# Four query blocks of the third layer computed in turned form, two more output blocks split, and a sixth area for high parts

### What does this kernel compute?

```python
def _L3_xattn_ref(latents, context, Wq, Wk, Wv, Wo):       # latents = layernorm(x)
    HIDDEN, N_HEADS, HEAD_DIM, N_KV_HEADS, N_GROUPS = 512, 32, 128, 4, 8
    b, q_len, _ = latents.shape; kv_len = q_len + context.shape[1]
    hidden_states = jnp.concatenate([context, latents], axis=1)
    q = (latents @ Wq).reshape(b, q_len, N_KV_HEADS, N_GROUPS, HEAD_DIM)
    k = (hidden_states @ Wk).reshape(b, kv_len, N_KV_HEADS, HEAD_DIM)
    v = (hidden_states @ Wv).reshape(b, kv_len, N_KV_HEADS, HEAD_DIM)
    scores = jnp.einsum('bqhgd,bkhd->bhgqk', q, k) / math.sqrt(HEAD_DIM)
    attn = jax.nn.softmax(scores.astype(jnp.float32), axis=-1)
    out = jnp.einsum('bhgqk,bkhd->bqhgd', attn, v).reshape(b, q_len, N_HEADS * HEAD_DIM)
    return out @ Wo
```

### What was edited?

Query blocks 0 to 3 of L3 are made by 16 matmuls of 128x128 with the weights stationary, so the result is already turned; ScalarE copies it, and VectorE no longer touches it. The factor 1/std is spread once to the partitions by four small matmuls and applied as the scale of the exponentials, which become two instructions of 128x256 for these groups. Output blocks 2 and 3 are split. The table of steps for L3 is written anew: steps 0, 1 and 2 have two blocks each, step 3 none, and o3 to o7 stand in steps 5 to 9. A sixth area for high parts lies over the keys and values of layer 2. Eight matmuls on zeros stand ahead of the first block of layer 0.

```diff
-FIRST_ZEROS, MORE_ZEROS = 8, 2
+FIRST_ZEROS, MORE_ZEROS, ZEROS_AHEAD = 8, 2, 8
 HALVED = 1
 PLAIN_QUERIES = 4
-SPLIT_OUTPUTS = {"L1": (), "L2": (0, 1, 4, 5, 6), "L3": (0, 1, 4, 5, 6, 7)}
+SPLIT_OUTPUTS = {"L1": (), "L2": (0, 1, 4, 5, 6), "L3": (0, 1, 2, 3, 4, 5, 6, 7)}
+DIRECT = [("L3", "q", g_) for g_ in range(PLAIN_QUERIES)]
...
-            ("L2", 8): named("L3", "kctx"), ("L2", 9): named("L3", "vctx"), ("L3", 8): named("L3", "o7"), ("L3", 9): [("F3", "base")]}
-for lay_ in ("L2", "L3"):
-    for i_, names_ in enumerate((("q4", "o0"), ("q5",), ("o1",), ("q6",), ("q7",), ("o4",), ("o5",), ("o6",))):
-        SPLIT_AT[lay_, i_] = named(lay_, *names_)
+            ("L2", 8): named("L3", "kctx"), ("L2", 9): named("L3", "vctx"), ("L3", 10): [("F3", "base")]}
+for i_, names_ in enumerate((("q4", "o0"), ("q5",), ("o1",), ("q6",), ("q7",), ("o4",), ("o5",), ("o6",))):
+    SPLIT_AT["L2", i_] = named("L2", *names_)
+for i_, names_ in enumerate((("q4", "o0"), ("q5", "o1"), ("q6", "o2"), (), ("q7",), ("o3",), ("o4",), ("o5",), ("o6",), ("o7",))):
+    SPLIT_AT["L3", i_] = named("L3", *names_)
...
+        own_ = block_[0] in ("L3", "F3") and block_[1] in ("q", "o", "base")
+        free_ = [k_ for k_ in range(HIGH_L1 if late_ else HIGH + own_)]
...
-TURNS += [("x", 5), ("L3", "k", "ctx"), ("x", 6), ("L3", "q", 0), ("L3", "k", "x")] + [("L3", "q", g_) for g_ in range(1, GROUPS)] + [("x", 7)]
+TURNS += [("x", 5), ("L3", "k", "ctx"), ("x", 6), ("L3", "k", "x")] + [("L3", "q", g_) for g_ in range(PLAIN_QUERIES, GROUPS)] + [("x", 7)]
...
+        with nc.sbuf_tensor("w_high5", [P, BLOCK], F32R) as sixth_high:
+            high.append(sixth_high)
+        kT.append(sb("kT1", NKV))
+        v.append(sb("v1", NKV))
...
+                if (use[0], "q", use[1]) in DIRECT:
+                    act.wait_ge(scales_ready, 1)
+                    for b in range(BPC):
+                        of_b = s_sb[:, b * 2 * P:(b + 1) * 2 * P]
+                        ins = nc.scalar.activation(of_b, of_b, ACT.Exp, scale=row_scales[:, b:b + 1])
+                    ins.then_inc(s_exp, 1)
+                    return
...
+                    k_ = DENSE.index((use[0], "q", use[1]))
+                    act.wait_ge(dense_full, k_ + 1)
+                    nc.scalar.activation(qT[n % 2][:, :].rearrange("p (b h r) -> p h b r", b=BPC, h=GH),
+                                         dense_bank[k_ % 2][:, :].rearrange("p (h b r) -> p h b r", h=GH, b=BPC), ACT.Copy)\
+                        .then_inc(dense_free[k_ % 2], 1)
+                    return
...
-                        if i in (GROUPS + 1, GROUPS + 2):
-                            high_half(at("L3", "v", "ctx") if lay == "L2" else at("F3", "base"), i - GROUPS - 1)
+                        if lay == "L2" and i in (GROUPS + 1, GROUPS + 2):
+                            high_half(at("L3", "v", "ctx"), i - GROUPS - 1)
+                        if lay == "L3" and i == GROUPS + 1:
+                            high_w(at("L3", "o", GROUPS - 1))
+                        if lay == "L3" and i > GROUPS + 1:
+                            high_half(at("F3", "base"), i - GROUPS - 2)
                         continue
                     if 0 <= i - LAG_O and i < GROUPS:
                         copy_o((lay, i - LAG_O))
                     if lay == "L1" and i == LAG_Q:
                         copy_queries((lay, 0))
-                    if lay == "L3" and i == 0:
-                        copy_queries((lay, 0))
-                        turned_keys("L3", "x")
+                    if lay == "L3":
+                        if i == 0:
+                            copy_queries((lay, 0))
+                            act.wait_ge(scales_full, 1)
+                            nc.scalar.activation(row_scales[:, :], pt_bank[:, 0:BPC], ACT.Copy, scale=float(HD) ** -0.5).then_inc(scales_ready, 1)
+                            turned_keys("L3", "x")
+                        for n in split_in(lay, i):
+                            high_w(n)
+                        if i >= LAG_P:
+                            copy_probs((lay, i - LAG_P), width)
+                        if i >= LAG_S:
+                            exp_scores((lay, i - LAG_S), width, scale)
+                        if i:
+                            copy_queries((lay, i))
+                        continue
...
-                    if i < GROUPS:
+                    if i < GROUPS and (lay, "q", i) not in DIRECT:
...
+            def direct_queries(use, phase, between):
+
+                n, m = at(*use), DENSE.index(use)
+                w, dst = by_chunk(ring[n % RING][:, :]), bank_free(use)
+                pe.wait_ge(loaded[n % RING], 16 * slot_loads(n))
+                plain_of(phase)(0)
+                plain_of(phase)(2)
+                for h in range(GH):
+                    for c in range(KC):
+                        ins = nc.tensor.matmul(dst[:, h * P:(h + 1) * P], w[:, c, h * HD:(h + 1) * HD], x32[:, c * P:(c + 1) * P],
+                                               start=c == 0, stop=c == KC - 1)
+                    if h in between:
+                        between[h]()
+                ins.then_inc(dense_full, 1)
+
+            def spread_scales():
+
+                pe.wait_ge(root_x, 7)
+                for b in range(BPC):
+                    for h in range(2):
+                        ins = nc.tensor.matmul(pt_bank[h * S:(h + 1) * S, b:b + 1], identity[:, b * S:(b + 1) * S], rstd, start=True, stop=True)
+                ins.then_inc(scales_full, 1)
...
+            for _ in range(ZEROS_AHEAD):
+                nc.tensor.matmul(k_bank, xT[0][:, 0, :], xT[0].rearrange("p c r -> p (c r)"), start=True, stop=True)
...
-                        inside = {2 if wide else 0: attention_parts} if i >= LAG_S else {}
-                        if i < PLAIN_QUERIES:
+                        inside = {(1 if i < PLAIN_QUERIES else 2) if wide else 0: attention_parts} if i >= LAG_S else {}
+                        if (lay, "q", i) in DIRECT:
+                            direct_queries((lay, "q", i), phase, inside)
+                        elif i < PLAIN_QUERIES:
                             dense_x((lay, "q", i), phase, inside)
                         else:
                             dense((lay, "q", i), x_rows, phase if i == PLAIN_QUERIES and not wide else None, inside)
                     if wide and i == 0:
 
+                        spread_scales()
                         dense_kept("k", phase)
-                        turn_rows(("L3", "q", 0))
                         dense_kept("v")
                         turn_rows(("L3", "k", "x"))
                     if lay == "L2" and i == 0:
                         turn_rows(("L2", "k", 1))
-                    if (1 if wide else 0) <= i - LAG_Q < GROUPS:
+                    if (PLAIN_QUERIES if wide else 0) <= i - LAG_Q < GROUPS:
```

More of the change, by code:

```diff
@@ L128, in high_slots @@
         late_ = block_ in (("L2", "k", 0), ("L2", "k", 1)) or block_[0] == "L1"
-        free_ = [k_ for k_ in range(HIGH_L1 if late_ else HIGH)]
+        own_ = block_[0] in ("L3", "F3") and block_[1] in ("q", "o", "base")
+        free_ = [k_ for k_ in range(HIGH_L1 if late_ else HIGH + own_)]
         slots.append(min(free_, key=lambda k_: last.get(k_, -1)))
@@ L220, in build @@
         squares, bk_row = rope_b, rope_a[:, :]
-        kT = [sb(f"kT{i}", NKV) for i in range(2)]
-        v = [sb(f"v{i}", NKV) for i in range(2)]
+        kT, v = [sb("kT0", NKV)], [sb("v0", NKV)]
+        with nc.sbuf_tensor("w_high5", [P, BLOCK], F32R) as sixth_high:
+            high.append(sixth_high)
+        kT.append(sb("kT1", NKV))
+        v.append(sb("v1", NKV))
         qT = [sb(f"qT{i}", GH * P) for i in range(2)]
@@ L238, in build @@
         half_stats = sb("half_stats", 12)
+        row_scales = sb("row_scales", BPC)
         idx8 = sb("idx8", 8, U32)
@@ L285, in build @@
         sum_half, x_half_added, x_most_added, out_stored_b = sem("sum_half"), sem("x_half_added"), sem("x_most_added"), sem("out_stored_b")
+        scales_full, scales_ready = sem("row_scales_full"), sem("row_scales_ready")
         gate_in, gate_out = sem("gate_in"), sem("gate_out")
@@ L448, in high_half @@
                     act.wait_ge(x_added, nth(SUMS, "L1"))
+                if j == 0 and HIGH_SLOTS[m] >= HIGH:
+                    act.wait_ge(*scored(last_group("L2")))
+                    act.wait_ge(o_full, nth(OUTS, last_group("L2")))
                 half = HALVES[j]
@@ L655, in attend @@
                         exp_scores((lay, i - LAG_S), width, scale)
-                        copy_queries((lay, i - LAG_Q))
+                        if (lay, "q", i - LAG_Q) not in DIRECT:
+                            copy_queries((lay, i - LAG_Q))
                         copy_probs((lay, i - LAG_P), width)
@@ L1435, in scores @@
                         keys = "x" if wide else 0 if g < GROUPS // 2 else 1
```

(9 more changed lines are left out.)

### What did one profiled run look like?

One profiled execution on the slowest core, in us unless ns is written; L12 is line 12 of the kernel. 1 busy time (PEld: TensorE's weight loads), 2 busy tenths in 40 slices (PEclk: granted clock), 3 DMA queues, 4 the chain that ended last, 5 costly groups with the idle time before them and its releaser, 6 DMA issues.

```text
span 304.3 us, 3972 instructions; the slowest of 8 cores (303.1 to 304.3 us)
## 1 busy us (share of the span) xinstructions
PE 293.0 (96%) x1391; PEld 182.6 (60%) x1391; DVE 208.4 (69%) x339; ACT 138.3 (45%) x262; POOL 12.1 (4%) x17
## 2 busy tenths in 40 slices
PE   8799999999999999999989999999999899999996
PEld 6344544566655445654557666666564678677885
DVE  4227324899986754457888886966249998775884
ACT  3521231364323442465746667522356635547540
POOL 1000100001111001000000000000000000000022
PEclk9999999999999999999999999999999999999999
DMA  6999999999999999999975896106999957000001
GB/s 180 278 334 302 359 322 330 333 309 354 332 324 341 328 275 284 293 283 279 255 249 187 272 255 202 60 0 184 323 266 306 295 176 251 6 0 1 2 0 34
DMA packets 11823, 69.73 MB, mean 229 GB/s; under 512 B 1446, under 2 KB 2470, under 8 KB 3996
## 3 DMA queue, kind: packets, MB, share of 16 engines
q1 hardware_dynamic: 11648, 69.34, 72.4%
q10 hardware_dynamic: 156, 0.14, 0.2%
HBM read 69.22 MB, written 0.26 MB: 228 GB/s over the span
## 4 chain that ended last, share of the span: by engine, by line
PE 67%; DVE 16%; issue 8%; ACT 4%; DMA 4%; SPq 1%; DVEq 0%; ACTq 0%
PE bank L1224 30%; PE bank L1149 6%; PE bank L1155 6%; PE bank L1162 5%; DVE w_low L758 5%; PE o_banks L1470 4%; PE bank L1307 4%; DMA w_ring<-in_w 4%; PE bank L1178 2%; PE bank L1455 2%; DVE small L1024 2%; PE bank L1480 2%; PE bank L1445 1%; ACT w_high L450 1%; DVE small L1036 1%
## 5 line engine op out<-in xcount | busy, mean ns | idle before, releaser
L758 DVE TENSOR_TENSOR w_low<-w_ring,w_high 128x2048 fp32r<-128x2048 f32 x28 | 63.9, 2288 | 8.8 <-ACT w_high L450 8.5
L450 ACT ACTIVATE w_high<-w_ring 128x1024 fp32r<-128x1024 f32 x56 | 55.6, 1048 | 0.0
L1224 PE MATMUL bank<-w_ring,oT 128*128 128x512 f32 x112 | 52.1, 599 | 1.7 <-DMA w_ring<-in_w 1.6
L1224 PE MATMUL bank<-w_ring,l_rows 128*128 128x512 f32 x112 | 51.7, 599 | 0.7 <-ACT l_rows L500 0.7
L1224 PEld LDWEIGHTS bank<-w_ring,l_rows 128*128 128x128 f32 x112 | 20.0, 190 | 21.1 <-issue 20.8
L1224 PEld LDWEIGHTS bank<-w_ring,oT 128*128 128x128 f32 x112 | 19.8, 190 | 21.0 <-issue 19.8
L504 ACT ACTIVATE qT<-bank 128x512 f32<-128x512 f32 x25 | 14.8, 593 | 33.5 <-PE bank L1307 33.4
L550 ACT ACTIVATE s_sb<-s_sb 128x256 f32<-128x256 f32 (+1 forms) x24 | 11.7, 489 | 32.4 <-DVE s_sb L1025 32.3
L1307 PEld LDWEIGHTS bank<-identity,rows 128*128 128x128 f32 x128 | 15.6, 140 | 11.6 <-issue 6.9
L1224 PE MATMUL bank<-w_ring,cT 128*128 128x512 f32 x48 | 22.4, 593 | 0.0
L1470 PE MATMUL o_banks<-pT,v 64*128 64x256 f32 (+1 forms) x96 | 19.6, 413 | 0.7 <-ACT pT L561 0.5
(11 more groups left out here) (184 smaller groups left out, 412.7 us busy)
## 6 DMA issues: line engine op xcount, KB each, us to landing
w_ring<-in_w SPq DMA_DIRECT2D x61, 1024.0 KB, 9.6
w_ring<-in_w SPq DMA_DIRECT2D x2, 512.0 KB, 6.9
packed<-in_packed SPq DMA_DIRECT2D x1, 512.0 KB, 26.3
bias_F<-in_biasF SPq DMA_DIRECT2D x2, 256.0 KB, 16.0
up_F<-in_upF SPq DMA_DIRECT2D x2, 256.0 KB, 7.9
gate_w<-in_gF SPq DMA_DIRECT2D x1, 504.0 KB, 20.1
up_F<-in_upF SPq DMA_DIRECT2D x1, 448.0 KB, 24.0
x<-in_x SPq DMA_DIRECT2D x1, 256.0 KB, 2.9
```

Source lines behind the costliest of these rows:

```text
L450: nc.scalar.activation(high_area(n)[:, half], ring[n % RING][:, half], ACT.Copy).then_inc(w_hi, 1)
L758: nc.vector.tensor_tensor(low_area(n), ring[n % RING][:, :], high_area(n).bitcast(F32), ALU.subtract).then_inc(w_lo, 1)
L1224: ins = nc.tensor.matmul(dst, lhs(c), w[:, c, :], start=first and c == 0, stop=last and c == KC - 1)
```

### What were the times without the change?

| what | before |
|---|---|
| device time, median of 3 | 307.56 us (307.39 to 329.91) |
| profiled execution: its own time | 306.05 us |
| profiled execution: span | 304.3 us (cores 303.1 to 304.3) |
| PE / DVE / ACT busy, whole span | 96% / 69% / 45% |
| 230 to 240 us: PE / DVE / ACT busy | 9.13 / 9.57 / 6.93 of 10 us |
| 240 to 250 us: PE / DVE / ACT busy | 9.42 / 9.57 / 2.47 of 10 us |
| 260 to 270 us: PE / DVE / ACT busy | 10.00 / 8.55 / 4.50 of 10 us |
| L3, one group: maximum L1024, subtraction L1025 | 0.69 us each |
| L3, one group: exponential L550 | 0.63 us |
| L3, one group: sum L1036, reciprocal L1037, product L1042 | 0.69, 0.18, 0.69 us |
| L3, eight records of 128x128 float32, scores L1445 | 0.89 us |
| low part of an output, L1032; copy of scaled queries, L877 | 0.68 us; 0.75 us |
| first block of layer 0 ends; second starts, released by its DMA | 12.35 us; 14.45 us |

### Faster or slower?

The change made the kernel slower: 324.12 us, median of 4 runs (320.46 to 341.30), against 307.48 us before. The profiled execution took 321.66 us, with spans of 315.1 to 319.9 us by core and mean granted clocks of 0.983 to 0.989, where the kernel before had 0.999 or 1.000 on all cores.

The account below looks back on a forecast made before the run. VectorE was taken to pace the third layer from 227 to about 248 us, then TensorE. Head with split outputs +1.1, end +6.2 and zeros +0.2 summed to +7.5 us: 315.0 us, range 311.0 to 317.5.

Parts of the forecast that it names:

- The cost of the end: End of third layer: late low parts of o5, o6, o7 delay the product with o7's low part by 6.2 us.
- The last stall: End of third layer: o7's low part, made after an output's copy and low part, stalls TensorE by 1.7 us.
- The head: Start of third layer: six early low parts move group 2's scores from 242.2 to 245.6; group 1's output 2.4 us later.
- The exponential: Head of third layer, before the scores of group 2: 0.7 us, now exposed, in VectorE's sequence.
- The direct queries: Third layer, query blocks: about 1.3 us of TensorE time saved over four, lost to VectorE's low parts.
- The split outputs: Third layer, two output blocks: 2.8 us each against 3.44 on TensorE, giving 1.3 us back over two.
- The zeros: Kernel start: 1.9 us of matmuls fall mostly into the wait for the second block and cost 0.2 us.
- The way to the other side: Step 8: VectorE reaches o5's low part early enough, head keeps half its gain, 2.6 us saved shows: 305 us.

### Why the direction was right and the size too small

The prediction forecast 315.0 us and a range up to 317.5; the kernel took about 321 us. The places where time would be lost were found ahead. The cost of the end was sized too small (6.2 us, where core 1 lost 8.6), the fall of TensorE's clock after a wait was priced at nothing, and the matmuls on zeros at the start were priced at 0.2 us, where three cores started late.

**The main cause, late low parts at the end.** A split output block needs a low part, which VectorE makes from the weights before TensorE can use it. The new table puts the outputs o3 to o7 in steps 5 to 9, so that o4 to o7 come one step later than before. VectorE then makes the low part of o5 after all its other work of step 8, and those of o6 and o7 each behind an output's copy. With nothing but o3 to o7 and the last base moved one step earlier the time fell from about 321 us to 311.6 and 312.1 us, by 9 of the 14 to 15 us lost. Some 2 us of the 9 belong to cores that started late in the one kernel and not in the other: the cores that started on time gained about 7 us of span (from 315.1 to 317.0 down to 308.5 to 309.8).

The prediction gave the end 6.2 us: a stall of 3.7 ahead of the product with the low part of o5, then 0.8 and 1.7 ahead of those of o6 and o7. The first was right: TensorE stood idle for 3.6 us, and its lateness on core 1 grew by 3.8. The next two grew it by 2.1 and 2.8. From the product with the low part of o5 to that of o6 the prediction allowed 4.9 us (4.1 before, and the 0.8). On core 1 it took 6.2 (289.37 to 295.57), on core 6, whose clock stayed up, 5.2 (289.89 to 295.11): 1.0 us is the clock, the rest is VectorE's chain, which is 0.3 us longer than reckoned. The last stall was priced as if the last output could multiply its high part during the wait. In the code all its waits stand ahead of the first matmul, so it begins 0.25 us after the low part is done and its low product another 0.54 later.

**The missing term, the clock.** The prediction priced every wait at its own length. After most long waits TensorE's granted clock fell from 1.00 to 0.50 (from 2.4 to 1.2 GHz): after the wait of 3.6 us on seven of eight cores, after the one of 2.4 us ahead of the last output on six. On core 1, nearly idle from 285 to 289, it was 0.50 from 290 to 293, and six matmul records on the chain that take 1.61 us at full rate took 2.61. On the six cores the last output's 24 records took 4.25 to 4.60 us instead of 3.1. With matmuls on unused data in the waits the clock stayed at 1.00 at the end, the 24 records took 3.0 us, and the spans were about 2 us shorter. The Trainium skill ("TensorE: Matmul & The Clock Gate", section "HAM oscillation — how this bites in real kernels") describes a kernel whose waits for data let the clock drop each time so that the next work starts at half rate; this trace agrees for most of its long waits, with 0.50 granted after them, but not for core 6, which waited 3.59 us and went on at 1.00. The same section charges half of the time spent throttled; for the 3 us at 0.50 on core 1 that would be 1.5 us, an estimate by that page, where the chain shows 1.0 (2.61 against 1.61).

**The head.** It was to lose 2.4 us up to the output of group 1, since six low parts of 2.2 to 2.3 us are made before the scores of group 2 may be written. It lost 3.2 on core 1 (3.5 by the trace, less 0.3 present when the layer begins). The exponential was priced 0.7 us and is two instructions that hold VectorE for 0.98; the rest lies in small gaps. The clock fell here too, at different places. On five cores it fell after the wait ahead of the scores of group 1 (on core 1 16 records took 3.48 us where others took 1.95); that is hidden by the wait for VectorE that follows, and filling the first wait with matmuls brought the output of group 1 no earlier. On three cores it fell only after that second wait, and there it is not hidden: from the scores of group 2 to the output of group 1 they needed 8.6 us, core 1 7.4.

**The direct queries.** The prediction said that computing the four query blocks in turned form saves little and that VectorE's low parts take it back. Alone on the kernel before they gave 0.4 us with an interval of 1.2 less to 0.4 more, at granted clocks near 0.95, so the first half holds. A loss in the head arises without them: with the queries made as before, the split outputs and six early low parts cost 1.7% (5.3 us, 4.1 to 6.6), about as much as the 5.8 us that are left with everything but the late lows. Both of these kernels have two low parts in step 5 beside the early ones, so how the 5 us divide between the head and that step is known from the trace of the latter only: 3.2 us of lateness at the output of group 1, a wait of 1.9 us ahead of the output of group 4.

**The split outputs.** Forecast 1.3 us back over two. Core 1 shows 0.8 from the output of group 1 to that of group 5, between which both lie.

**The zeros.** Forecast 0.2 us. On the kernel before they changed nothing (ratio 0.9999, 0.9967 to 1.0031). In the changed kernel the second block of layer 0 began up to 3.4 us later than before (17.79 against 14.41 us, core 7, the slowest core), on three cores on which TensorE had waited for the context. Without the zeros the changed kernel took 1.9 us less, but these are two executions each, and that the zeros turned a late context into a late start is argued from the traces. That the context may come late was not in the range.

**How this adds up.** The slowest core in the profile, core 7, ended at 319.9 us where it ended at 304.1 before, 15.8 us later. Taking the stretches of the layer from core 1, the forecast of 7.5 was short by 2.4 at the end, 0.8 in the head and 0.5 in the split outputs; core 7 adds 1.5 for its last output at half rate and about 3 for its late start. This is an estimate over two cores.

**The way to the other side**, that VectorE would reach o5's low part in time because its waits shrink, did not come about: its work of step 8 ended at 287.1, and TensorE stood idle for 3.6 us.

### What carries over to other kernels?

When a table says in which step an operand is prepared, check for each entry the moment it is ready against the moment it is used; a step too late at the drain, where the preparing engine works behind the output's own copies, costs the wait again for each block. Where TensorE's own work follows a wait on the critical path, put a range on the wait: here waits of 2.3 to 3.6 us were followed by work at half rate on most cores and not on all, at 1.0 to 1.5 us each. Before expecting a gain from a slightly cheaper form of one product, see which engine sets the pace of that stretch: here the direct queries gave at most 1.2 us by themselves.

### What did the runs show of the hardware?

- Equal waits in one execution of one program are not followed by equal clocks. After a wait of 2.3 us the granted clock fell on five cores of eight, after one of 3.59 us on seven, after one of 2.4 us on six. So the last of these costs 2.4 us on two cores and 3.6 to 3.9 us on six.
- The fall shows after the wait, not in it: clock 1.00 in the idle stretch 285 to 289 of core 1, 0.50 in 290 to 293 with TensorE fully busy. The first records behind a wait can still run at full rate: on core 0 TensorE starts again at 291.83, and the clock is 0.98 from 292 to 293 and 0.50 after that.
- Matmuls on unused data in two waits (14 and 10 of 128x512) kept the clock at 1.00 behind them on all six cores that were not at a lower clock throughout.
- Eight matmuls of 128x512 on zeros took 3.78 us (about 0.46 us each) at the start of core 7 and 2.1 us (0.24 each) on core 1 of the same execution. Ahead of them core 7 had a wait of 0.42 us for the context that core 1 had not, and the transposes behind it were slow already (1.06 against 0.60 us for 4). The wait alone does not explain it: cores 0 and 4 waited 0.18 and 0.86 us, had transposes of 1.05 us too, and made the zeros at 0.24 us each. The column of the granted clock says 1.00 for all of them there, so at the start of a kernel the durations have to be read beside it.
